# Multilevel attention: an earlier place for the values and the first exponentials, a later one for the other exponentials

**Trace summary.** The page is one execution under the profiler, slowest core; times in us unless marked ns, Lnnn a source line. Parts: engine busy times, 40 slices in busy tenths (PEclk is TensorE's granted clock), DMA queues, the critical chain, the costliest instruction groups (busy, mean ns, idle before and its releaser), DMA issues. The chain is left out here.

```text
span 7140.7 us, 223931 instructions
## 1 busy us (share of the span) xinstructions
PE 6014.5 (84%) x85514; PEld 3994.5 (56%) x85514; DVE 4915.9 (69%) x8518; ACT 3471.2 (49%) x5724; POOL 3045.1 (43%) x1935
## 2 busy tenths in 40 slices
PE   6999999752997877759987997899799879978995
PEld 4666666531775555536654665566466546655663
DVE  4888888246114554458976896788588768967985
ACT  4888888311333444225543554455355435544552
POOL 0000000000001000138865884788388658847882
PEclk7999999775998998779999999999899999999998
DMA  4000000000000000013332332233233323322332
GB/s 143 18 18 18 18 18 17 16 2 24 0 0 9 2 2 2 5 42 72 74 76 55 73 75 67 64 74 72 61 73 73 76 56 73 74 66 65 74 72 58
DMA packets 383744, 335.75 MB, mean 47 GB/s; under 512 B 176103, under 2 KB 270602, under 8 KB 382218
## 3 DMA queue, kind: packets, MB, share of 16 engines
q1 hardware_dynamic: 383370, 330.53, 18.4%
HBM read 79.39 MB, written 50.34 MB: 18 GB/s over the span
## 5 line engine op out<-in xcount | busy, mean ns | idle before, releaser
L2711 POOL TENSOR_TENSOR loc_rnorm<-loc_floor,minus_half 128x16 f32<-128x16 f32 x384 | 1117.5, 2910 | 277.9 <-DVE loc_floor L2525 256.1
L2385 PE MATMUL loc_p_w<-layer_wqkv,loc_sT 128*128 128x512 f32 x2304 | 1176.7, 620 | 13.6 <-DVE loc_part L2512 13.1
L2703 POOL TENSOR_TENSOR loc_rot<-loc_rot,loc_part 128x512 f32<-128x512 f32 x768 | 969.4, 1282 | 123.6 <-DVE loc_part L2512 123.6
L2510 DVE TENSOR_TENSOR loc_rot<-loc_p_w,layer_table 128x512 f32<-128x512 f32 x768 | 527.8, 687 | 332.8 <-ACT loc_square L2614 289.5
L496 DVE CUSTOM_DVE_ANT_0 att_biased<-att_p_s,time_bias 128x1024 f32<-128x1024 f32 x512 | 625.5, 1222 | 176.4 <-PE att_p_s L428 99.6
L546 ACT ACTIVATE att_probs<-att_biased,att_least 128x1024 f32<-128x1024 f32 x512 | 590.8, 1154 | 180.4 <-DVE att_least L496 170.7
L2614 ACT ACTIVATE loc_square<-loc_p_w 128x512 f32<-128x512 f32 x768 | 436.2, 593 | 491.8 <-PE loc_p_w L2385 491.1
L437 PE MATMUL att_p_t<-ident,att_probs 128*128 128x128 f32 x4096 | 565.4, 276 | 26.5 <-DVE att_pT L504 14.7
L437 PEld LDWEIGHTS att_p_t<-ident,att_probs 128*128 128x128 f32 x4096 | 469.8, 141 | 168.3 <-issue 59.6
L2512 DVE TENSOR_TENSOR loc_part<-loc_p_w,layer_table 128x512 f32<-128x512 f32 x768 | 523.0, 681 | 0.0
L2385 PEld LDWEIGHTS loc_p_w<-layer_wqkv,loc_sT 128*128 128x128 f32 x2304 | 367.3, 193 | 277.9 <-ACT loc_v L2622 121.5
(11 more groups left out here) (412 smaller groups left out, 11924.2 us busy)
## 6 DMA issues: line engine op xcount, KB each, us to landing
loc_vw<-loc_v SPq DMA_DIRECT2D x3060, 64.0 KB, 2.0
layer_rows<-mirror SPq DMA_DIRECT2D x388, 32.0 KB, 1.7
mirror<-x_tok SPq DMA_DIRECT2D x192, 64.0 KB, 1.6
layer_chunk<-mirror SPq DMA_DIRECT2D x96, 128.0 KB, 2.5
mirror<-x_tok SPq DMA_DIRECT2D x48, 256.0 KB, 2.3
layer_wqkv<-in_L_ffn_Wqkv SPq DMA_DIRECT2D x7, 1536.0 KB, 7.9
q_terms<-prj_parts SPq DMA_DIRECT2D x24, 384.0 KB, 3.2
att_q<-q_terms SPq DMA_DIRECT2D x64, 144.0 KB
```

Source lines behind the costliest of these rows:

```text
L2385: pe.matmul(p_w[n % 2][:], sT[:, s, :], wqkv[:, m * CH:(m + 1) * CH], start=True, stop=True).then_inc(s_w, 1)
L2510: dve.tensor_tensor(rot[:, m], x, cos.to_broadcast([P, HH, LOCAL_DH]), ALU.mult)
L2703: pool.tensor_tensor(rot[:, m], rot[:, m], part[:, m], ALU.add).then_inc(s_add, 1)
L2711: pool.tensor_tensor(rnorm[:, half], floor_[:, half], g.minus_half[:, 0:LOCAL_HEADS], ALU.pow).then_inc(s_pow, 1)
```

**Starting point.**

| what | us |
|---|---|
| median of 3 runs (lowest to highest) | 7146.45 (7141.06 to 7153.31) |
| the profiled execution | 7142.51 |
| its span in the profile | 7140.7 |
| one sequence's stretch of the stage, 2550 to 2677 us | 127.0 |
| busy there: TensorE / VectorE / ScalarE / GpSimd | 103.25 / 66.87 / 60.10 / 6.57 |
| granted TensorE clock there | 0.94 of full speed |

**Task.**

```python
def _mla(q, k, v, m=64, p=8, L=4):          # q is divided by sqrt(d)
    # level 0: each query sees 64 near keys, in a band over its own block of 64 and the one before
    S = einsum('bcqd,bckd->bcqk', Qc, Kwin)
    # levels 1 to 4: 8 pooled keys each, of the block before
    Al = einsum('bcwd,bcpd->bcwp', q_blocks, Kprev)
    mn = stack([A.max(-1) for A in As], -1).min(-1)      # least of the five levels' maxima
    exps = [exp(A - mn) for A in As]
    esum = sum(scale_l * exps[l].sum(-1))
    out = einsum('bcqk,bckd->bcqd', Cfull, Vwin) + sum_l einsum('bcwp,bcpd->bcwd', Cs[l], Vprev)
...
q, k, v = split(x @ W_attn + b_attn, 3)
o = _mla(heads(q), heads(k), heads(v))
return o @ W_proj + b_proj
```

**Modification.** On TensorE the values of the next tile are issued before the second product of the tile before, and the turning back of that product stands ahead of the last projection where there are projections. On ScalarE the exponentials come in two parts: the first two blocks ahead of the projections' copies, and the other three blocks after the copies of the first two turns and of the context.

```diff
                         after2 = (b, j + 2) if j + 2 < TB else (following, j + 2 - TB)
+                        values(b, "V", j, after[1], t + 2)
                         if not first(b, j):
                             mix(*before(b, j))
-                        values(b, "V", j, after[1], t + 2)
-                        for item in ITEMS_OF.get(j, ()):
+                        items = ITEMS_OF.get(j, ())
+                        for n, item in enumerate(items):
+                            if n and n + 1 == len(items) and not first(b, j):
+                                turn_back(t - 1)
                             project(b, f"I{item}", j, item, b * SEQ + HALF if j < 4 else following * SEQ)
-                        if not first(b, j):
+                        if not items and not first(b, j):
                             turn_back(t - 1)
                         turn(b, j, 0)
                         turn(b, j, 1)
...
-                def exponentials(b, j):
+                def exponentials(b, j, parts):
...
-                    for n, (lo, hi) in enumerate(((0, 2), (2, 4), (4, 5))):
+                    for lo, hi in parts:
...
                         keep_values(b, "V", j, slot((j + 1) % TB))
+                        exponentials(b, j, ((0, 2),))
                         for item in ITEMS_OF.get(j, ()):
                             if item == 0 and not first(b, j):
                                 act.wait_ge(s_s, t)
                             keep_projected(b, f"I{item}", j, item, 1 if j < 4 else 0)
-                        exponentials(b, j)
                         keep_turned(b, j, 0)
                         keep_turned(b, j, 1)
                         if not first(b, j):
                             keep_context(t - 1)
+                        exponentials(b, j, ((2, 4), (4, 5)))
                         keep_turned(b, j, 2)
                         keep_turned(b, j, 3)
                         keep_turned(b, j, 4)
```

**Estimate beforehand.** TensorE was taken to set the multilevel stage's pace, standing only where it waits for ScalarE. 24 tiles of 1.6 us and eight of 0.65 us made about 43 us, 40 kept: 7106 us, range 7088 to 7128.

**Effect.** Faster: a run takes 1.2% less time than it did.

| what | before | after |
|---|---|---|
| median of 4 runs, us | 7145.24 (7141.06 to 7153.31) | 7060.03 (7056.71 to 7061.65) |
| ratio, 95% interval | | 0.9881 (0.9868 to 0.9893) |
| span of the profiled execution, us | 7140.7 | 7058.9 |

The kernel is 85 us faster, 1.2%, twice the 40 us that were forecast.

What follows compares the result with a forecast made beforehand.

Steps and rivals of the forecast that it cites:

- Which waits end: Three-projection tiles: TensorE's waits for ScalarE before second product, first two turns and extras go: 0.87, 1.29, 0.84 us.
- The new wait: Last projection and second turn: banks freed later, projection copies coming about 1.0 us later; net gain 1.6 us per tile.
- The values: Before the second product: 0.71 us of values fit into the 0.87 us wait; without projections hiding them gives nothing.
- Tiles without projections: ScalarE's copies lead there; only the 0.69 us wait before the extras falls, 0.65 us of it, in eight tiles.
- Together: Whole stage: 24 tiles of 1.6 us and eight of 0.65 us, about 43 us, of which 40 kept.
- The clock: New gaps in TensorE's work might put some 20 more tiles at low clock, 60 us, 7166 us; chance of slower 0.03.
- The opening: First tile and the loop's seams: for them the sum of about 43 us was lowered to 40.

**Why the prediction was right in its direction and half the size.**

The main cause of the 85 us: ScalarE no longer takes its exponentials between the copies that TensorE waits for. With the exponentials' move alone, TensorE's order left as it was, the kernel took 7066.09 us against 7143.12 for the runs of before beside it, 77 us; the whole change took 7060.03 us against 7145.24.

Below, an interval runs from one tile's result to the next, a seam is the tile in which the loop over sequences jumps back, the opening runs from the layer norm ahead of the stage to the first result, and the full clock is a granted clock of 1.00.

Two steps of the forecast failed. It took the projections' copies to be delayed by a whole exponential, and so set about 1.2 us per tile against the gain, where a new wait of 0.43 us was measured. And it put nothing for the low clock that the kernel before already paid, which with the seams and the opening is most of what it missed: by the shorter waits alone, some 56 us over the 32 tiles of the stage, the kernel would take about 7089 us (estimate, 7145 less 56).

- **Which waits end: right.** The forecast had the waits ahead of the second product, of the first two turns and of the extras, with three projections 0.87, 1.29 and 0.84 us, as what the change takes away. Over some 23 tiles of the loop the waits for the exponentials fell from 26.7 to 3.4 us and those of the extras for a copy from 17.4 to 1.1. Both halves of the exponentials' move are needed: with the first exponential alone moved ahead, a three-projection tile took 15.8 us and still waited 0.93 us ahead of the extras; with the others alone moved behind, it took 15.9 and still waited 1.36 us ahead of the turns; with both 14.7, from 16.4. That TensorE stands only where it waits for ScalarE leaves out the seams, where it stood for 3.4 to 3.6 us before and 3.1 to 3.4 after with no engine to wait for.
- **The new wait: sized wrongly.** The forecast set about 1.2 us (2.84 less 1.6) against the 2.84 us taken away, since the projections' copies come a whole exponential later, and kept 1.6 us per tile with projections. Measured were 2.07 to 2.17, and in a tile with projections the largest of the new waits is 0.43 us, ahead of the second turn. The step that failed is that the copies are delayed by all of the exponential. ScalarE stood idle ahead of those copies, as the first rows below show (the values' copy, then the three); the three idle times make 1.01 us, and most of the exponential, 1.06 us, fits into them. Counted from the start of the values' copy, the three copies started after 0.86, 1.72 and 2.76 us before, and after 1.21, 1.78 and 3.12 us after: 0.35, 0.06 and 0.36 us later. ScalarE's timeline, first before, then after, where the first exponential stands behind the values' copy:

```profile
2567.30 0.38 ACT L1549 ACTIVATE mla_vw<-mla_p_x 128x256 f32<-128x256 f32 x1
2568.16 0.69 ACT L1539 ACTIVATE mla_q<-mla_p_x,mla_bqs 128x512 f32<-128x512 f32 x1 [0.48 <-PE mla_p_x L1377]
2569.02 0.69 ACT L1539 ACTIVATE mla_k<-mla_p_x,mla_bqk 128x512 f32<-128x512 f32 x1 [0.17 <-PE mla_p_x L1377]
2570.06 0.69 ACT L1539 ACTIVATE mla_k<-mla_p_x,mla_bqk 128x512 f32<-128x512 f32 x1 [0.36 <-PE mla_p_x L1377]
```

```profile
2596.67 0.38 ACT L1552 ACTIVATE mla_vw<-mla_p_x 128x256 f32<-128x256 f32 x1
2596.93 1.06 ACT L1562 ACTIVATE mla_probs<-mla_diff 128x1024 f32<-128x1024 f32 x1
2597.88 0.69 ACT L1542 ACTIVATE mla_q<-mla_p_x,mla_bqs 128x512 f32<-128x512 f32 x1
2598.45 0.70 ACT L1542 ACTIVATE mla_k<-mla_p_x,mla_bqk 128x512 f32<-128x512 f32 x1
2599.79 0.69 ACT L1542 ACTIVATE mla_k<-mla_p_x,mla_bqk 128x512 f32<-128x512 f32 x1 [0.64 <-PE mla_p_x L1377]
```

- **The values: overrated.** The forecast counted all 0.71 us of them with projections and nothing without. Alone the move gave 0.44, 0.25 and 0.13 us with three, two and no projections; on top of the exponentials' move it gave 0.12 to 0.14 us in every tile. The turning back ahead of the last projection, which the forecast didn't price by itself, is worth 0.30 us with three projections. So the two sizes that were off, the new wait's and the values', partly cancel in the 1.6 us, by luck.
- **Tiles without projections: right in size.** 0.65 us were forecast, 0.69 and 0.72 measured. Of these 0.55 to 0.60 came with the exponentials' move alone; the values, put at nothing there, gave the rest.
- **Together** the waits give some 53 us between the first and the last result, 56 over all 32 tiles, where 43 were summed over the 32 and 40 kept.
- **The clock: the wrong sign.** The forecast named the low clock only as the way in which the kernel could become slower, and took none of it as a cost that the kernel before already paid. In the profiled execution 11 of its 29 intervals away from the loop's seams ran below the full clock, up to 3.4 us longer than their like; after, none did. Low tiles, some 21 us, and shorter seams, some 5, are 26 of the 78.7 us between the first and the last result. That TensorE's waits are what lowers it was tested by adding work: nine useless transposes per tile, in waits that stayed, went with all 29 intervals at 1.00 in the profiled execution and made the kernel 0.17% faster (interval 0.07 to 0.26%). Such tiles were 6 with the values alone moved, 2 and 1 with either half of the exponentials' move, one profiled execution of each. The useless work is worth 14 us in the medians and 21.0 us in the profiled stage; as the kernel before spreads over 37 us from run to run, the clock's share of the 85 us is known only to lie in about that range. The Trainium skill, TensorE: Matmul & The Clock Gate, "A second HAM failure mode: psum-queue depth-cycling", tells of another kernel in which frequent short idles between groups of matmuls made the clock swing between its two levels and cost throughput. By that account fewer idles give time back beyond their own length, and the trace agrees: TensorE's idle part of a three-projection tile at the full clock fell from 3.11 to 1.03 us, and the low tiles went.
- **The opening: sized too small.** The sum had two tiles of 1.6 us there, and the forecast then took some 3 us off for the first tile and the seams. From the layer norm to the first result it is 10.1 us less. Before, the first turns there waited 3.15 us for the table load of ScalarE and the exponentials, and the first far scores behind them ran at the low clock (1.98 us); after, the table load stands ahead of the projections' copies, the longest wait from there on is 1.41 us, and the same scores take 1.09. First the rows of before, then those of after:

```profile
2288.88 1.28 ACT L1559 ACT_TABLE_LOAD   x1
...
2291.28 1.09 PE L1433 MATMUL mla_p_x<-ident,mla_probs 128*128 128x128 f32 x8 [3.15 <-ACT mla_probs L1559]
...
2298.09 1.98 PE L1423 MATMUL mla_p_e<-mla_kx,mla_q 128*64 128x128 f32 x16
```

```profile
2292.43 1.28 ACT L1562 ACT_TABLE_LOAD   x1
...
2295.41 1.12 PE L1377 MATMUL mla_p_x<-xT,mla_wq 128*128 128x512 f32 x2 [1.41 <-ACT mla_q L1542]
...
2300.51 1.09 PE L1423 MATMUL mla_p_e<-mla_kx,mla_q 128*64 128x128 f32 x16
```

  With the useless transposes in the kernel before, the first turns still waited 2.60 us and the opening kept 93.2 us, which fits a shorter wait there as what kept the clock.

What stays open: why TensorE's clock fell in some tiles of the kernel before and not in their like, and how much of the seams' 23.4 and 24.5 us before, 19.3 and 19.7 after, is clock.

**What to carry to other kernels.**

Where one engine serves another with several short copies, look for a long operation that stands between them: it may go where its engine idles for want of input, and what it delays is the operation less that idle time, not the whole of it: here 0.06 to 0.36 us of 1.06. Both ends of such an operation count: moved half, each half here removed one wait and left the other. And before summing waits, read the granted clock of each tile: tiles below the full clock in the kernel before are time that shorter waits can give back, so they belong in the sum and not only among the risks.

**What was not expected of the hardware.**

Useless matmuls made the kernel faster: nine transposes of the identity per tile, 0.71 us for five of them, in waits of 0.7 to 1.4 us, took the median from 7143.12 to 7129.47 us and the spread of the runs from 37 to 9 us. The same tile, with the same instructions, ran at either of TensorE's two levels, 1.2 and 2.4 GHz: its far scores took 1.98 or 1.09 us. So TensorE's waits cost more than their length in some tiles and not in others, and the kernel before was the less steady for it.
